# Second attention loop: bank 7's uses placed anew, output projection tile by tile, last pair normalised one step later

## The chip, the cores and the metric

One program runs on one core of a Trainium2 chip. The metric is the device time of one execution in microseconds (us); three runs of the kernel before have a median of 2976.36 us (2973.28 to 2980.1). Engines: TensorE (PE) for matrix products and transposes, VectorE (DVE), ScalarE (ACT), GpSimd (POOL), and SyncE (SP), whose queue issues the DMAs.

## The reference

`reference()` is a model of two layers on x of shape (8, 512, 256), each an attention and a mixture of experts with a residual sum and a normalisation behind each. The change lies in layer 1's attention and router:

```python
q = _apply_rope((x @ Wq.T).reshape(B, S, 16, 16).transpose(0, 2, 1, 3), cos, sin)   # k likewise, v without rope
scores = q @ k^T / sqrt(16), causal; attn = softmax(scores); out = attn @ v
y = out.transpose(0, 2, 1, 3).reshape(B, S, 256) @ Wo.T
x = layernorm(x + y)
logits = h @ router_w.T; probs = softmax(logits)          # 64 experts
top_vals, top_idx = top_k(probs, 8); top_vals /= top_vals.sum()
comb = zeros(T, 64) with top_vals at top_idx; gate of the shared expert = sigmoid(h @ shared_expert_gate_w.T)
```

The experts behind it read `comb` transposed (the share) from DRAM.

## The kernel before

The program runs five stages in a row: layer 0's attention, layer 0's experts, `attend_and_route` (layer 1's attention and router), and layer 1's experts. Only `attend_and_route` (L1228 to L1994) is touched. All tensors lie transposed as the products need them, fp32 or fp32r (a value split into a high and a low part, with three products for one).

Work is by batch b (8 of 512 tokens), by step p (4 in a batch, one for each group g of 4 heads) and by fill f (12 in a step). `over_batches` writes the order for every engine: batches 0, 1 and 7 are written out, batches 2 to 6 are a hardware loop, and two more steps (b = 8) end the attention of batch 7. Each engine runs its own `step` with the same p and f, in order; semaphores alone tie them together. 48 fills are one batch.

In each fill PE makes two things. `score` computes the scores of group p of batch b into banks 0 to 2 of PSUM in turn, and DVE's `maxima` (L1829) takes the masked row maxima; fill f on PE waits for the maxima of fill f - 3. `score_T` computes the transposed scores of the group two steps older, with the peaks as a 49th row, into banks 3 to 5; ACT's `exps` (L1709) takes the exponentials, POOL masks them, and `weigh` (L1506) multiplies them with v into bank 6 (at fills 1, 5, 9 and 10). ACT copies the weighed group out at fill 1, SP moves the sums and the rows (`pack`), DVE takes reciprocals, SP stores them and loads them spread over the partitions (`store_recip`, `spread_recip`), and DVE's `normalised` (L1845) scales a pair of groups in attnT.

Everything else that PE writes goes through one bank, SHARED = 7, one use after the other, each waiting until DVE or ACT has read the last: the row of peaks of a group (`peak_rows` L1491, read by ACT's `copy_peaks` L1715), the projections of the next batch's q and k in four halves (`project` L1516, read by DVE's `products` L1815, then `rotate` on POOL, `high_part` on ACT, `low_part` on DVE, `store_part` on SP), v in two halves (`values` L1523, `values_T` L1529, read by ACT), the output projection of the batch before in pairs of token tiles (`outputs` L1537, read by DVE's `sums` L1849, which also takes the normalisation's statistics; POOL's `norm_rstd_pool`, DVE's `results` L127), the result's transposes (`transposed` L1545, read by ACT L1749 and DVE's `low_results` L1862), the router's logits (`route_T` L1553, ACT's `copy_logits_T` L1736, `logits_back` L1559, DVE's `shift` L1877 to L1879, ACT's `exponentials`, DVE's `shares` L1884 to L1894) and the share (`comb_T` L1566, ACT's `copy_comb_T` L1745, SP's `store_share`). `shared_bank` in PE's block says at which fill each use stands, and with which wait; the `step` of ACT and DVE name the fills of the readers.

Before the change the outputs of b - 1 stand at fill 10 of step 2 and fill 0 of step 3, their transposes and the router's product in step 3, and logits, `shift` and `shares` in step 0 of the batch after.

SP's `step` issues, in this order: `pack`, `row_of_peaks`, `store_recip`, `spread_recip` and `load_stack` in each step; `store_part` in steps 1 and 2; `keep_result` last but one in step 3; `store_share` first in step 2. Each of its waits (`hold`) stops all that is behind it in the queue.

## Time and profile before

| | |
|---|---|
| median of 3 runs | 2976.36 us (2973.28 to 2980.1) |
| profiled execution | 2979.52 us, span 2977.8 us, mean granted clock 0.902 |
| PE busy | 2528.8 us (85%) |
| DVE, ACT, POOL busy | 1663.1 (56%), 1211.3 (41%), 635.3 (21%) us |
| the loop of `attend_and_route` | first score at 1166.9 us, last transposed score at 1797.2, next stage from 1842.8 |
| batches 0 to 7 (from first score to first score) | 55.95, 76.72, 78.52, 82.13, 81.83, 81.85, 81.49, 68.51 us |

The page's chain that ended last covers layer 1's experts alone (PE L971 22%, L984 11%), for it stops at the barrier between the stages; what bounds the loop is read from stage windows, from waits and from the timeline. Waits are given in us; "busy" of PE grows when the granted clock is at its lower level, since the same matmul then takes twice the time.

### The profile page before, as it was taken

What the parts mean: (1) busy time and instruction counts of PE and PEld (TensorE: products, weight loads), DVE (VectorE), ACT (ScalarE), POOL (GpSimd) and SP (SyncE); (2) the same over time, 40 slices, a digit from 0 to 9 for tenths busy, and PEclk for the clock granted to TensorE, in tenths of its full rate; (3) what the DMA queues carried; (4) which work ended last, traced back from release to release, by engine and by line L of the source; (5) the groups of instructions that cost most, each with busy time, mean ns of one, the idle gap of its engine ahead of it and who ended that gap; (6) DMA issues with size and microseconds to landing.
All of it is one profiled execution on the core that took longest, in us unless ns stands there. A gap on an engine that the chain in (4) does not pass through costs nothing. (4 is left out here: it accounts for less than half of the span.)

```text
span 2977.8 us, 42785 instructions
## 1 busy us (share of the span) xinstructions
PE 2528.8 (85%) x11856; PEld 1885.7 (63%) x11856; DVE 1663.1 (56%) x3822; ACT 1211.3 (41%) x2415; POOL 635.3 (21%) x785
## 2 busy tenths in 40 slices
PE   7788774799999994877777774999999999999997
PEld 5556553587878772443343333888788878887886
DVE  6776764466666765765555652444454454445444
ACT  3443441354545551543434442344333333333332
POOL 1112110000000001322222321333233323333332
PEclk9789896899999995877777776999999999999998
DMA  2000001654545444433334412433344334343332
GB/s 109 8 14 7 7 0 24 140 144 115 145 115 144 111 113 113 121 105 89 99 97 108 110 49 60 114 111 111 96 123 114 114 88 130 112 115 103 111 111 76
DMA packets 117342, 281.15 MB, mean 94 GB/s; under 512 B 23336, under 2 KB 24360, under 8 KB 116600
## 3 DMA queue, kind: packets, MB, share of 16 engines
q1 hardware_dynamic: 117240, 280.01, 35.2%
q8 instruction: 38, 0.62, 0.1%
q14 instruction: 64, 0.52, 0.1%
HBM read 237.19 MB, written 34.11 MB: 91 GB/s over the span
## 5 line engine op out<-in xcount | busy, mean ns | idle before, releaser
L1208 POOL TENSOR_TENSOR moe1e_scaled<-moe1e_silu,moe1e_share 128x512 f32<-128x512 f32 x256 | 332.2, 1297 | 717.7 <-ACT moe1e_silu L1069 717.7
L1116 DVE TENSOR_TENSOR moe1e_act<-ps,moe1e_scaled 128x512 f32<-128x512 f32 x264 | 182.5, 691 | 493.5 <-POOL moe1e_scaled L1208 493.5
L971 PE MATMUL ps<-xT_high,moe1e_guh 128*128 128x512 f32 (+1 forms) x1056 | 413.0, 391 | 17.9 <-DVE moe1e_gul L1103 16.6
L971 PE MATMUL ps<-xT_high,moe1e_gul 128*128 128x512 f32 (+1 forms) x1056 | 411.5, 390 | 0.0
L971 PE MATMUL ps<-xT_low,moe1e_guh 128*128 128x512 f32 (+1 forms) x1056 | 411.4, 390 | 0.0
L1085 ACT CAST moe1e_acth<-moe1e_act 128x512 fp32r<-128x512 f32 x264 | 164.1, 621 | 478.6 <-DVE moe1e_act L1116 478.6
L1829 DVE CUSTOM_DVE_ANT_0 ps<-ps,c_causal 128x384 f32<-128x384 f32 (+3 forms) x512 | 241.2, 513 | 190.0 <-PE ps L1471 183.8
L1709 ACT ACTIVATE c_probs<-ps 128x512 f32<-128x512 f32 (+1 forms) x384 | 193.3, 525 | 320.0 <-PE ps L1484 318.7
L971 PEld LDWEIGHTS ps<-xT_high,moe1e_guh 128*128 128x128 f32 x1056 | 198.6, 188 | 63.2 <-issue 19.0
L1069 ACT ACTIVATE moe1e_silu<-ps 128x512 f32<-128x512 f32 x264 | 157.9, 598 | 193.2 <-PE ps L971 193.2
L1126 DVE TENSOR_TENSOR moe1e_actl<-moe1e_act,moe1e_acth 128x512 fp32r<-128x512 f32 x264 | 181.8, 689 | 95.1 <-ACT moe1e_acth L1085 94.8
L971 PEld LDWEIGHTS ps<-xT_high,moe1e_gul 128*128 128x128 f32 x1056 | 198.5, 188 | 41.6
L971 PEld LDWEIGHTS ps<-xT_low,moe1e_guh 128*128 128x128 f32 x1056 | 198.7, 188 | 41.0
L984 PE MATMUL ps<-moe1e_acth,moe1e_dh 128*128 128x512 f32 x528 | 207.1, 392 | 9.8 <-DVE moe1e_z L1133 8.4
L984 PE MATMUL ps<-moe1e_actl,moe1e_dh 128*128 128x512 f32 x528 | 206.7, 392 | 0.0
L984 PE MATMUL ps<-moe1e_acth,moe1e_dl 128*128 128x512 f32 x528 | 206.6, 391 | 0.0
L1471 PE MATMUL ps<-c_k_stack,c_q_stack 48*128 48x384 f32 (+3 forms) x512 | 165.1, 420 | 45.4 <-DMA c_k_stack<-parts 21.9
L1471 PEld LDWEIGHTS ps<-c_k_stack,c_q_stack 48*128 48x128 f32 x512 | 95.2, 223 | 162.2 <-issue 96.3
L1126 DVE TENSOR_TENSOR moe0e_actl<-moe0e_act,moe0e_acth 128x512 fp32r<-128x512 f32 x192 | 137.8, 717 | 78.4 <-ACT moe0e_acth L1085 74.9
L1121 DVE TENSOR_TENSOR moe0e_act<-moe0e_silu,moe0e_share 128x512 f32<-128x512 f32 x184 | 127.1, 691 | 97.2 <-ACT moe0e_silu L1069 77.9
L971 PE MATMUL ps<-xT_high,moe0e_guh 128*128 (+1 forms) x384 | 153.5, 400 | 32.4 <-DVE moe0e_gul L1103 30.8
L1085 ACT CAST moe0e_acth<-moe0e_act 128x512 fp32r<-128x512 f32 x192 | 119.2, 621 | 119.7 <-DVE moe0e_act L1121 118.8
(255 smaller groups left out, 5128.0 us busy)
## 6 DMA issues: line engine op xcount, KB each, us to landing
moe1e_share<-share SPq DMA_DIRECT2D x256, 256.0 KB, 3.8
moe1e_raw<-in_units SPq DMA_DIRECT2D x128, 384.0 KB, 3.0
moe0e_share<-share SPq DMA_DIRECT2D x92, 512.0 KB
moe0e_raw<-in_units SPq DMA_DIRECT2D x92, 256.0 KB, 3.8
parts<-c_high SPq DMA_DIRECT2D x64, 256.0 KB, 3.3
c_q_stack<-parts SPq DMA_DIRECT2D x64, 192.0 KB, 3.5
c_k_stack<-parts SPq DMA_DIRECT2D x64, 192.0 KB, 4.3
parts<-c_low SPq DMA_DIRECT2D x32, 256.0 KB, 3.2
```

Of the source, the lines that this page charges most:

```text
L971: last = nc.tensor.matmul(ps[:, 2 * h + part, :], a, x[:, c, ds(blk * BLOCK + h * T, T)], start=c == 0 and n == 0, stop=c == DC - 1 and n ...
L984: last = nc.tensor.matmul(ps[:, 4 + 2 * c + h, :], a, x, start=i == 0 and n == 0, stop=i == U - 1 and n == 2)
L1069: nc.scalar.activation(silu[:, h, :], ps[:, 2 * h, :], ACT.Silu).then_inc(s.silu_ready, 1)
L1085: nc.scalar.copy(acth[:, k, h, :], act_all[:, k, h, :]).then_inc(s.act_hi, 1)
L1116: nc.vector.tensor_tensor(act_all[:, k, h, :], ps[:, 2 * h + 1, :], scaled[:, h, :], ALU.mult)\
L1121: nc.vector.tensor_tensor(act_all[:, k, h, :], silu[:, h, :], shares[:, T * h:T * h + T], ALU.mult)\
L1126: nc.vector.tensor_tensor(actl[:, k, h, :], act_all[:, k, h, :], acth[:, k, h, :].bitcast(F32), ALU.subtract)\
L1208: nc.gpsimd.tensor_tensor(scaled[:, h, :], silu[:, h, :], shares[:, T * h:T * h + T], ALU.mult)\
L1471: return nc.tensor.matmul(ps[:, f % 3, col:col + P * (qt + 1)], q_stack[row:row + 3 * HD, j, P * qt:P * qt + P], k_stack[row:row + 3 * HD, ...
L1709: nc.scalar.activation(probs[:, (g + n) % 2, i ^ 1, 0:SIZE[n]], ps[:, 3 + f % 3, 0:SIZE[n]], ACT.Exp, scale=SCALE1).then_inc(s.exp_done, 1)
L1829: last = nc.vector.tensor_tensor_reduce(out=ps[:, f % 3, col:col + width], in0=ps[:, f % 3, col:col + width], in1=causal[:, T - width:T], ...
```

## The change

The uses of bank 7 get other fills. PE: the row of peaks at fill 1 of each step instead of 2; projections at fill 11 of step 0, 3 and 10 of step 1, 3 of step 2; v's first half and its transposes at 7 and 8 of step 1, the second half at 7 and 9 of step 2; the outputs of b - 1 tile by tile at fills 3, 4, 6 and 7 of step 3; transposes, router product, logits and share of batch b - 2 at fills 3, 6 and 9 of step 0, fill 5 of step 1 and fill 5 of step 2. The readers on ACT and DVE and POOL's `rotate` and normalisation follow. `shares` moves to fill 0 of step 2. `normalised` of the second pair moves from fill 9 of step 2 to fill 0 of step 3. On SP, `keep_result` goes to the start of step 0, `store_share` behind the row of peaks in step 2, and the parts of step 1 behind `spread_recip`. The share of batch 6 is now made after the steps.

```diff
@@ -1416,8 +1416,8 @@
                     load_stack(0, g)
 
             def step(b, p, scored, weighed, last, more, routed):
-                if routed and p == 2:
-                    store_share(b - 2)
+                if routed and p == 0:
+                    keep_result(b - 2)
                 done = ((b, p - 3) if p == 3 else (b - 1, p + 1) if last else None)
                 if done:
                     pack(*done)
@@ -1426,19 +1426,15 @@
                         row_of_peaks(b, p - 1)
                 elif last:
                     row_of_peaks(b - 1, 3)
-                if more and p == 1:
-                    store_part(b + 1, 0)
+                if routed and p == 2:
+                    store_share(b - 2)
                 if done:
                     store_recip(*done)
-                if more and p == 1:
-                    store_part(b + 1, 1)
                 if done:
                     spread_recip(*done)
-                if more and p == 2:
-                    store_part(b + 1, 2)
-                    store_part(b + 1, 3)
-                if p == 3 and last:
-                    keep_result(b - 1)
+                if more and p in (1, 2):
+                    store_part(b + 1, 2 * p - 2)
+                    store_part(b + 1, 2 * p - 1)
                 if weighed and scored:
                     tb, tg = weighed
                     if p < 2 or more:
@@ -1529,14 +1525,13 @@
                     last = nc.tensor.transpose(ps[:, SHARED, P * kt:P * kt + P], vT[:, P * kt:P * kt + P], ident[:])
                 last.then_inc(s.vT_ready, 1)
 
-            def outputs(b, pair):
+            def output(b, qt):
                 pe.wait_ge(s.attn_ready, 2 * (b + 1))
-                for t in range(2):
-                    at = P * (2 * pair + t)
-                    for c in range(G // 2):
-                        last = nc.tensor.matmul(ps[:, SHARED, D * t:D * t + D], attnT[:, c, at:at + P], wo[:, c, :],
-                                                start=c == 0, stop=c == G // 2 - 1)
-                last.then_inc(s.y_ready, 1)
+                for c in range(G // 2):
+                    last = nc.tensor.matmul(ps[:, SHARED, D * (qt % 2):D * (qt % 2) + D], attnT[:, c, P * qt:P * qt + P],
+                                            wo[:, c, :], start=c == 0, stop=c == G // 2 - 1)
+                if qt % 2:
+                    last.then_inc(s.y_ready, 1)
 
             def transposed(b, i):
                 pe.wait_ge(s.xn_ready, QT * (b + 1))
@@ -1569,75 +1564,89 @@
             def shared_bank(b, p, f, scored, last, more, routed):
 
                 if p == 0:
...
+                    if f == 1 and last:
+                        if routed:
+                            pe.wait_ge(s.z_ready, QT * (b - 1))
                         peak_rows(b - 1, 3)
...
+                    if f == 3 and routed:
+                        pe.wait_ge(s.peaks_copied, group(b, 0))
+                        transposed(b - 2, 0)
+                    if f == 6 and routed:
+                        pe.wait_ge(s.xT_lo, 2 * b - 3)
+                        transposed(b - 2, 1)
+                    if f == 9 and routed:
+                        route_T(b - 2)
+                    if f == 11 and more:
+                        if routed:
+                            pe.wait_ge(s.lt_copied, b - 1)
+                        else:
+                            wait(pe, s.peaks_copied, group(b, 0))
                         project(b + 1, 0, 0, SHARED)
...
+                elif p == 1:
+                    if f == 1 and scored:
+                        if more:
+                            pe.wait_ge(s.proj_read, 4 * b + 5)
+                        else:
+                            pe.wait_ge(s.lt_copied, b - 1)
+                        peak_rows(b, 0)
+                    if f == 3 and more:
+                        pe.wait_ge(s.peaks_copied, group(b, 1))
                         project(b + 1, 0, 1, SHARED)
...
+                    if f == 5 and routed:
                         if more:
                             pe.wait_ge(s.proj_read, 4 * b + 6)
+                        elif scored:
+                            pe.wait_ge(s.peaks_copied, group(b, 1))
+                        logits_back(b - 2)
+                    if f == 7 and scored:
+                        if routed:
+                            pe.wait_ge(s.l_copied, b - 1)
                         else:
...
+                            pe.wait_ge(s.proj_read, 4 * b + 6)
                         values(b, 0)
...
+                    if f == 8 and scored:
                         values_T(b, 0)
...
+                    if f == 10 and more:
                         pe.wait_ge(s.v_copied, 2 * b + 1)
...
                         project(b + 1, 1, 0, SHARED)
...
+                elif p == 2:
+                    if f == 1:
+                        if more:
+                            pe.wait_ge(s.proj_read, 4 * b + 7)
+                        else:
+                            pe.wait_ge(s.v_copied, 2 * b + 1)
+                        peak_rows(b, 1)
+                    if f == 3 and more:
+                        pe.wait_ge(s.peaks_copied, group(b, 2))
                         project(b + 1, 1, 1, SHARED)
...
+                    if f == 5 and routed:
                         if more:
                             pe.wait_ge(s.proj_read, 4 * b + 8)
                         else:
...
+                            pe.wait_ge(s.peaks_copied, group(b, 2))
                         comb_T(b - 2)
...
+                    if f == 7:
                         if routed:
                             pe.wait_ge(s.combT_copied, b - 1)
...
+                        else:
                             pe.wait_ge(s.proj_read, 4 * b + 8)
...
                         values(b, 1)
...
+                    if f == 9:
                         values_T(b, 1)
...
+                else:
+                    if f == 1:
                         pe.wait_ge(s.v_copied, 2 * b + 2)
...
+                        peak_rows(b, 2)
+                    if f == 3 and last:
+                        pe.wait_ge(s.peaks_copied, group(b, 3))
+                        output(b - 1, 0)
+                    if f == 4 and last:
+                        output(b - 1, 1)
+                    if f == 6 and last:
                         pe.wait_ge(s.z_ready, QT * b - 2)
...
+                        output(b - 1, 2)
                     if f == 7 and last:
...
+                        output(b - 1, 3)
 
             def step(b, p, scored, weighed, last, more, routed):
                 for f in range(FILLS):
@@ -1677,11 +1686,13 @@
 
             def after():
                 weigh(B - 1, G - 1, 2)
+                pe.wait_ge(s.l_copied, B - 1)
+                comb_T(B - 2)
                 pe.wait_ge(s.combT_copied, B - 1)
-                for i in range(2):
-                    if i:
+                for qt in range(QT):
+                    if qt == 2:
                         pe.wait_ge(s.z_ready, QT * (B - 1) + 2)
-                    outputs(B - 1, i)
+                    output(B - 1, qt)
                 pe.wait_ge(s.z_ready, QT * B)
                 for i in range(2):
                     if i:
@@ -1761,24 +1772,24 @@
                         copy_peaks(b, p - 1)
                     if f == 2 and p == 0 and last:
                         copy_peaks(b - 1, 3)
...
+                    if routed and p == 0 and f in (3, 6):
+                        transposed(b - 2, f // 3 - 1)
+                    if routed and p == 0 and f == 9:
+                        copy_logits_T(b - 2)
+                    if scored and p == 1 and f == 7:
                         values(b, 0)
...
+                    if more and p in (1, 2) and f in (7, 8):
+                        high_part(b + 1, 2 * (p - 1) + f - 7)
+                    if scored and p == 1 and f == 9:
                         values_T(b, 0)
...
+                    if routed and p == 1 and f == 10:
+                        exponentials(b - 2)
+                    if routed and p == 2 and f == 5:
+                        copy_comb_T(b - 2)
+                    if p == 2 and f == 8:
                         values(b, 1, b - 1 if routed else None)
...
+                    if p == 2 and f == 10:
                         values_T(b, 1)
...
 
             def before():
                 for i, loaded in enumerate(w_loaded):
@@ -1793,6 +1804,7 @@
 
             def after():
                 copy_weighed(B - 1, G - 1)
+                copy_comb_T(B - 2)
                 for i in range(2):
                     transposed(B - 1, i)
                 act.wait_ge(s.share_stored, 16 * (B - 1))
@@ -1897,31 +1909,31 @@
                 for f in range(FILLS):
                     if scored:
                         maxima(b, p, f)
...
+                    if routed and p == 0 and f in (4, 7):
+                        low_results(b - 2, f // 3 - 1)
+                    if more and (p, f) in ((0, 11), (1, 4)):
+                        products(b + 1, 0, p, SHARED)
+                    if f == 6 and p == 3:
+                        reciprocals(b, 0)
+                    elif f == 6 and last:
+                        reciprocals(b - 1, p + 1)
+                    if routed and p == 1 and f == 6:
                         shift(b - 2)
...
+                    if more and p in (1, 2) and f in (8, 9):
+                        low_part(b + 1, 2 * (p - 1) + f - 8)
+                    if more and (p, f) in ((1, 11), (2, 4)):
+                        products(b + 1, 1, p - 1, SHARED)
+                    if routed and p == 2 and f == 0:
                         shares(b - 2)
...
                     if last:
                         if p == 1 and f == 3:
                             normalised(b - 1, 0)
...
+                        if p == 3 and f == 0:
                             normalised(b - 1, 1)
...
+                        if p == 3 and f in (5, 8):
+                            sums(b - 1, f // 3 - 1)
+                        if p == 3 and f == 11:
                             results(b - 1)
...
 
             def before():
                 nc.vector.memset(nb.power[:], -0.5).then_inc(s.consts_set, 1)
@@ -1946,6 +1958,7 @@
                         low_part(0, 2 * q + j)
 
             def after():
+                shares(B - 2)
                 reciprocals(B - 1, G - 1)
                 normalised(B - 1, 1)
                 for pair in range(2):
@@ -1981,10 +1994,10 @@
                 for f in range(FILLS):
                     if weighed:
                         mask_fill(*weighed, f)
-                    if last and p == 3 and f == 3:
+                    if last and p == 3 and f == 9:
                         norm_rstd_pool(nc, pool, s, nb, QT, b - 1)
-                    if more and p < 2 and f >= 10:
-                        rotate(b + 1, 2 * p + f - 10)
+                    if more and p in (1, 2) and f in (5, 6):
+                        rotate(b + 1, 2 * (p - 1) + f - 5)
 
             def before():
                 pool.wait_ge(s.consts_set, 6)
```

## Rows read from the trace of the kernel before

**Rows 1.** Stage windows by batch: length; PE, PEld, DVE, ACT, POOL busy; clock; DMA; GB/s.
```profile
1222.85:1299.57 76.72, 58.92 (x349) 31.17 (x348) 46.25 (x162) 32.34 (x66) 22.91 (x55) 0.77 0.42 107
1299.57:1378.09 78.52, 59.40 (x357) 31.97 (x356) 50.63 (x183) 33.25 (x70) 23.12 (x54) 0.80 0.39 105
1378.09:1460.22 82.13, 59.48 (x358) 32.39 (x356) 50.65 (x183) 33.41 (x70) 23.12 (x54) 0.79 0.37 100
...
1623.90:1705.39 81.49, 62.65 (x357) 32.65 (x356) 50.77 (x183) 33.70 (x70) 23.82 (x54) 0.75 0.37 100
1705.39:1773.90 68.51, 51.73 (x333) 26.62 (x331) 42.97 (x171) 30.83 (x66) 17.35 (x50) 0.80 0.26 63
```

**Rows 2.** Stage windows of the four steps of batch 4, and their sum.
```profile
1460.22:1480.26 20.04, 15.26 (x93) 8.34 (x92) 11.92 (x50) 7.84 (x17) 5.22 (x13) 0.83 0.22 55
1480.26:1499.17 18.91, 15.69 (x92) 8.00 (x91) 14.78 (x48) 8.99 (x18) 7.13 (x14) 0.73 0.48 128
1499.17:1519.11 19.94, 13.52 (x90) 7.59 (x88) 9.79 (x36) 9.05 (x19) 6.36 (x14) 0.86 0.54 152
1519.11:1542.05 22.94, 17.19 (x94) 9.22 (x92) 14.13 (x49) 7.91 (x16) 5.13 (x14) 0.68 0.27 70
sum 81.83, PE 61.66 PEld 33.15 DVE 50.63 ACT 33.79 POOL 23.83; mean PE 15.41 PEld 8.29 DVE 12.66 ACT 8.45 POOL 5.96
```

**Rows 3.** Waits of PE in batch 4: who waited for whom, total us, times, longest.
```profile
PE ps L1537 <- DVE c_attnT L1845: 4.0, 1, 4.0
PE ps L1491 <- DVE c_shifted L1879: 3.3, 1, 3.3
...
PE ps L1545 <- DVE xT_low L1862: 1.9, 1, 1.9
```

**Rows 4.** Timeline of DVE in step 2: start, us, line, what [idle before <- releaser].
```profile
1514.20 0.69 DVE L1845 TENSOR_TENSOR c_attnT<-c_attnT,c_spread 128x512 f32<-128x512 f32 x1 [4.10 <-DMA c_spread<-recips]
```

**Rows 5.** Timeline of SP's queue in step 2.
```profile
1504.56 0.29 SPq L1367 DMA_DIRECT2D peaks<-c_peaks  x1
1507.16 1.51 SPq L1371 DMA_DIRECT2D c_q_stack<-peaks  x2
1508.86 0.38 SPq L1388 DMA_DIRECT2D recips<-c_recip  x1
1510.45 0.64 SPq L1398 DMA_DIRECT2D c_spread<-recips  x1
...
1519.70 0.89 SPq L1361 DMA_DIRECT2D c_q_stack<-parts  x2
```

**Rows 6.** Timeline of DVE at the loop's back edge (L1322), batch 3 to 4.
```profile
1460.56 0.43 DVE L1829 CUSTOM_DVE_ANT_0 ps<-ps,c_causal 128x256 f32<-128x256 f32 x1 [2.31 <-PE ps L1471]
...
1463.97 0.70 DVE L1829 CUSTOM_DVE_ANT_0 ps<-ps,c_causal 128x512 f32<-128x512 f32 x1 [2.91 <-PE ps L1471]
```

**Rows 7.** Timeline of PE: first matmul of a projection, and the score behind it.
```profile
1474.53 0.50 PE L1516 MATMUL ps<-xT_high,c_wh 128*128 x1 [0.38 <-DVE c_prod L1815]
...
1476.12 0.39 PE L1471 MATMUL ps<-c_k_stack,c_q_stack 48*128 48x256 f32 x1
```

**Rows 8.** Groups of DVE instructions in batch 4: count | busy us, mean ns | idle before.
```profile
L1829 DVE CUSTOM_DVE_ANT_0 ps<-ps,c_causal 128x128 f32<-128x128 f32 (+2 forms) x64 | 30.3, 513 | 25.5 <-PE ps L1471 24.9 <-issue 0.2
...
L1815 DVE TENSOR_TENSOR c_prod<-ps,c_rope 128x512 f32<-128x512 f32 x8 | 5.1, 682 | 0.0
...
L1862 DVE TENSOR_TENSOR xT_low<-ps,xT_high 128x512 f32 x2 | 1.4, 688 | 0.0
```

**Rows 9.** Timeline of DVE: first and last instruction of `shares` in batch 4.
```profile
1478.58 0.60 DVE L1884 MAX8 c_top<-c_expd 128x8 f32<-128x64 f32 x4
...
1483.18 0.20 DVE L1894 RECIPROCAL c_comb<-c_gates 128x8 f32<-128x8 f32 x1
```

**Rows 10.** Stage windows of single steps: batch 1 step 1, batch 7 step 1, last step.
```profile
1239.30:1253.00 13.70, 11.35 (x86) 5.89 (x85) 11.48 (x39) 8.83 (x19) 5.95 (x14) 1.00 0.57 135
...
1721.80:1733.30 11.50, 8.57 (x78) 4.30 (x78) 8.51 (x34) 7.49 (x16) 4.32 (x12) 1.00 0.41 85
...
1784.30:1797.20 12.90, 11.05 (x56) 4.58 (x52) 0.95 (x2) 6.06 (x13) 4.17 (x13) 0.50 0.10 32
```

More of the change, by code:

```diff
@@ L1571, in shared_bank @@
                 if p == 0:
-                    if f == 0 and routed:
-                        logits_back(b - 2)
-                    if f == 2 and routed:
-                        pe.wait_ge(s.l_copied, b - 1)
-                    if f == 2 and last:
-                        peak_rows(b - 1, 3)
-                    if f == 4 and more:
-                        wait(pe, s.peaks_copied, group(b, 0))
-                        project(b + 1, 0, 0, SHARED)
-                    if f == 7 and more:
-                        pe.wait_ge(s.proj_read, 4 * b + 5)
+                    if f == 1 and last:
+                        if routed:
+                            pe.wait_ge(s.z_ready, QT * (b - 1))
+                        peak_rows(b - 1, 3)
@@ L1583, in shared_bank @@
                         project(b + 1, 0, 1, SHARED)
-                    if f == 10 and scored:
+                    if f == 5 and routed:
                         if more:
                             pe.wait_ge(s.proj_read, 4 * b + 6)
+                        elif scored:
[4 more added lines that the diff above has]
+                            pe.wait_ge(s.l_copied, b - 1)
@@ L1598, in shared_bank @@
                         project(b + 1, 1, 0, SHARED)
-                    if f == 7 and more:
-                        pe.wait_ge(s.proj_read, 4 * b + 7)
+                elif p == 2:
[7 more added lines that the diff above has]
+                        pe.wait_ge(s.peaks_copied, group(b, 2))
@@ L1601, in shared_bank @@
                         project(b + 1, 1, 1, SHARED)
-                    if f == 10 and routed:
+                    if f == 5 and routed:
                         if more:
```

65 lines of the change are left out of this document (removed).

## The prediction

> **What bounds the kernel now.** Stage windows come first. The loop that the diff touches runs eight batches; batches 3 to 6 take 82.13 to 81.49 us each, mean 81.8, and in them TensorE (PE) is busy some 60 us, VectorE (DVE) 50.7, ScalarE (ACT) 33.5, at a granted clock of 0.75 to 0.81, which is a mixture of the two levels 1.2 and 2.4 GHz [rows 1]. No engine is full: about 20 us of each batch are waits of PE, and part of its busy time is slow only because it waited. The same view by step shows where: the four steps of batch 4 take 20.04, 18.91, 19.94 and 22.94 us, and the last has the lowest clock, 0.68 [rows 2].
>
> The list of waits of PE in that batch names the places [rows 3]: 4.0 us for the normalised attnT (L1845) ahead of the output projection, 3.3 us for DVE's `shifted` ahead of the row of peaks, 1.9 us for xT_low between the two transposes. What the list doesn't sum up is that a wait holds both streams, since PE is in order: scores, transposed scores and the uses of bank 7 share one queue.
>
> The first wait is a chain. In step 2 DVE stands 4.10 us ahead of L1845 [rows 4]. The SP queue shows why [rows 5]: the reciprocal's store goes out at 1508.86, behind the two loads of peaks at 1507.16 that waited for the store of peaks at 1504.56; `spread` is issued at 1510.45, and DVE goes on at 1514.20. With the maxima of fill 10 queued behind L1845 on DVE, the scores of fill 11 on PE come late too. The second wait sits at the loop's back edge: DVE's last maximum of batch 3 starts at 1460.56, its next one at 1463.97, idle 2.91 us, though PE's step began at 1460.22; then `shift` has to read the bank before PE may reuse it [rows 2, 6].
>
> **The change part by part.** It adds no arithmetic and removes none: the same matmuls, copies and DMAs, the output pair split into two halves of the same eight matmuls, with y_ready still once per pair. So the sum is one of waits. Times below are counted from a step's first score. I follow, for one batch of the loop, who releases whom, with durations of rows: a projection 1.59 us at the high clock (1474.53 to 1476.12) [rows 7], the maxima of a step 30.3/4 = 7.6 us, a pair of products 5.1/4 = 1.3, a 128x512 subtraction, copy or scaling 0.7 or less [rows 8], `shares` 1478.58 to 1483.38 = 4.8 [rows 9]. Smaller pieces are estimates from the same rows: a group of four transposes 0.6, an ACT copy with its handshake 0.7, the projection of one token tile 0.9.
>
> *Step 3.* L1845 moves from fill 9 of step 2 to fill 0 of step 3. The reciprocal is now at fill 6 of step 2 (about 13 us in), and the same store and spread (1508.86 to 1514.20, 5.3 us) end near 18.5 us, when step 2 ends: the 4.1 us are covered. The cover gone (a step 2 of 15 us), 3 us come back. Then output tiles 0 and 1 at fills 3 and 4 (done at 6.4 us), DVE's sum after fill 5 at 8.7, tiles 2 and 3 to 10.8, second sum and statistics to 14.5. PE is free earlier but needs the maxima of fill 9 for the next step's first score: 15 us. `results` is now last in the step on DVE, ahead of the jump. I take 16, with ends 15 and 17 (output tiles at the low clock).
>
> *Step 0.* `shift` and `shares` leave DVE here, low_results and one pair of products stay or come. The jump stays, and `results` (1.5 us, an estimate from four 128x256 operations) now runs just before it, so DVE's first maximum ends about 6.6 us into the step: 0.8 last maxima, 1.9 results with its wait, 3.1 jump, 0.8. PE has three fills of scores ahead and the row of peaks, some 2.4 us, then stands at fill 3: about 4.2 us, against 3.3 before. This stall is not removed but grows. After it: transpose, copy, subtraction twice, the router at fill 9, its copy, a projection at fill 11. At the high clock 17 us, at the low one 20.5; I take 19, nearer the middle since such a stall lies in batch 4's step 0 too, whose row shows 0.83 [rows 2].
>
> A rule speaks of that jump: the Trainium skill, page Advanced Engine Details and Errata, section Control Flow Timing, puts a compare-and-branch at about 108 ns. DVE's 2.91 us of idle time contradict that here, so far as what follows the branch belongs to it; by the page's figure each of four batches would be about 3 us shorter, by the row nothing is gained. I go by the row.
>
> *Step 1.* It becomes the fullest for bank 7: peaks, projection, logits, values, their transposes, another projection. Each next one waits for a reader of the last: products at 7.8 us release the logits, `shift` at 11.2 the values, their copy the transposes at 13.5, the copy into v at 15.6 the projection, which ends at 17.2. Thus 17.5 at the high clock, 20.5 at the low, I take 18.5; before it was 18.91, with the 4.8 us of `shares` in it. The cost of more uses is what eats that gain.
>
> *Step 2.* `shares` is now at fill 0. PE has the peaks and a projection to do in the meantime (to 5.5 us), then waits for the maxima of fill 1 until about 7.5: 2 us of stall. Products end at 11.3, comb_T and its copy at 12.6, values 14.1, copy 16, transposes 16.5, end 17.5. Ends 17.5 and 19.5, I take 18.5.
>
> Sum 16 + 19 + 18.5 + 18.5 = 72.0 a batch, from 66.9 to 77.5; DVE's own sum, 50.7 busy + 2.9, lies below. Against 81.8 that is 9.8 less (14.9 to 4.3); times four batches 39 (60 to 17). Batch 2 has no jump before it: 8 less. Batch 1, which took 76.7 [rows 1] and loses the output chain's stall from both its long steps: 15 less (16 to 8). Batch 7, without projections, 68.51: 7 less (10 to 2). The T-only steps and the end: `shares` of batch 6 now falls behind the last scores, ahead of SP's store_share and hence of the last pack; 4.8 us, mostly beside the last weighing: 2 more (0 to 5). Batch 0: 0. Together 39 + 8 + 15 + 7 - 2 = 67.
>
> The SP queue gets one new wait. pack(b, 0) holds for the outputs of b - 1, which now end at fill 7 of step 3 and not in its first fill; behind it stand the row of peaks, the reciprocal's store and the next stack. From the store of peaks at 1504.56 to the issue of its loads is 2.6 us [rows 5]; with issue and landing the peaks arrive some 7.5 us after the outputs, at 18.3 of step 3, while PE wants them at 15. PE then stands 3 us at the next step's first fill, but DVE's maxima start only at 20.9 anyway: it costs nothing as long as `results` and jump last longer. Likewise the loads of the next batch's stack, at 1519.70 before [rows 5], go out about 5 us later in step 3 and still have some 3.5 us to spare.
>
> **The rivals.** (a) The clock rises: PE's work per batch is 61.66 us at 0.77 [rows 2], 47.5 at full. With 11 us of idle time and a clock of 0.85 a batch takes 67, total gain about 93 us: 2887. For it: two steps of like work, at 1239.30 and 1721.80, ran wholly at 1.00, in 13.70 and 11.50 us [rows 10]. Against: both lack the router's work.
>
> The Trainium skill, page TensorE: Matmul & The Clock Gate, section What's actually happening, says that throttling is the default state and activity releases it; those two steps agree, and it is this rival's rule.
>
> (b) The handshakes bind: every step at its slow end, 77.5. Gain 17 + 4 + 8 + 2 - 5 = 26: 2953. For it: the step at 1784.30 stayed at 0.50 throughout [rows 10]. (c) Nothing: the output stall only moves to step 3's start, because spread lands late behind store_share, and step 0's stall grows by as much: 2976. Against it: 5.3 us of cover as counted.
>
> (d) Slower: the many short waits hold PE at the low clock for most of a batch. With idle 11 us and 47.5 us of work, a batch equals today's 81.8 at a clock of 0.67 and is longer below that; at 0.60 it takes 90, +8 a batch, with five such batches and smaller losses beside them about +35: 3011. For it: 0.68 in step 3 today; against: whole batches stood at 0.75 or more with longer waits.
>
> **How the numbers follow.** The profiled execution took 2979.52 us, 1.7 around its span; the median shown is 2976.36, 3.2 lower. 2979.5 - 67 = 2912.5, less 3.2: 2909. Chances: forecast 0.56 (its own ends 2885 to 2940), (a) 0.14, (b) 0.14, (c) 0.07, (d) 0.09. The range 2878 to 2953 leaves out (c), (d) and a little of (a). A difference under 0.2% (6 us) can't be told from none: faster 0.84, within 0.06, slower 0.10.
>
> **What would show it.** Batches of 70 to 74 us in the stage windows; no wait of PE over 1.5 us for L1845; a wait of about 4 us at fill 3 of step 0, released by L1829, right behind `results` and the jump; DVE's `shares` in step 2 with PE idle some 2 us after the projection; peaks landing late, but no longer step 0 for it. Wrong if the mean clock falls under 0.67, if L1845 still waits for `spread` 3 us, or if the time before 1160 or after the loop moves.

## The result: 15 us faster, where 67 were forecast

The changed kernel takes 2958.61 us (median of six runs, 2953.87 to 2966.38), the kernel before 2973.61 beside it: a ratio of 0.995, interval 0.9933 to 0.9967. Timed once more on another chip it gave 2952.71 against 2977.67, a ratio of 0.9922 (0.9896 to 0.9947). So it is faster, by 15 to 25 us; the forecast was 2909, from 2878 to 2953.

The profiled execution took 2963.02 us, its span 2961.3. The stage windows by batch answer [rows 1] (start and end, length, busy times of PE, PEld, DVE, ACT and POOL, granted clock, DMA share, GB/s); batch 1 is first, batches 2 to 6 follow, batch 7 is last:

```profile
1231.49:1300.06 68.57, 56.40 (x333) 28.89 (x333) 44.64 (x162) 31.46 (x64) 24.09 (x55) 0.79 0.43 110
1300.06:1378.29 78.23, 62.12 (x354) 32.14 (x355) 49.84 (x184) 33.99 (x70) 23.82 (x54) 0.77 0.42 105
1378.29:1454.32 76.03, 59.46 (x355) 31.02 (x356) 48.88 (x180) 33.92 (x70) 23.50 (x54) 0.81 0.42 107
...
1528.24:1607.02 78.78, 62.92 (x354) 32.36 (x355) 51.25 (x189) 34.10 (x70) 24.70 (x57) 0.76 0.40 104
...
1683.19:1752.83 69.64, 56.81 (x330) 27.88 (x331) 43.59 (x174) 31.99 (x66) 17.88 (x51) 0.70 0.28 62
```

Batches 3 to 6 average 76.2 us, 5.6 less than before, where 9.8 were forecast. PE's busy time is what it was, some 60 us; its idle time fell from 20.2 us in batch 4 (81.83 - 61.66, [rows 2]) to 16 in batch 5 (78.78 - 62.92), not to the 11 that the prediction counts with. The steps of batch 5, as [rows 2]:

```profile
1528.24:1548.50 20.26, 19.04 (x88) 8.96 (x88) 10.70 (x41) 8.69 (x17) 4.75 (x15) 0.55 0.35 87
1548.50:1567.57 19.07, 14.62 (x95) 8.15 (x96) 12.57 (x41) 8.77 (x19) 6.95 (x13) 0.91 0.30 78
1567.57:1586.90 19.33, 14.36 (x90) 7.80 (x90) 14.15 (x56) 9.00 (x19) 6.75 (x13) 0.82 0.50 126
1586.90:1607.02 20.12, 14.90 (x86) 7.45 (x85) 13.83 (x52) 7.64 (x16) 6.24 (x16) 0.77 0.45 124
```

What PE waited for in the whole loop, first before and then after (who waited for whom, total us, times, longest):

```profile
PE ps L1537 <- DVE c_attnT L1845: 25.1, 7, 4.9
...
PE ps L1491 <- DVE c_shifted L1879: 16.1, 6, 3.9
PE ps L1545 <- DVE xT_low L1862: 13.5, 7, 2.1
```

```profile
PE ps L1467 <- DVE c_row_max L1841: 21.1, 20, 4.4
PE ps L1467 <- DMA c_q_stack<-peaks: 19.0, 6, 3.8
PE ps L1512 <- ACT c_peaks L1726: 12.3, 13, 1.0
PE ps L1519 <- DVE c_shifted L1891: 11.4, 6, 2.0
...
PE ps L1480 <- DMA c_q_stack<-peaks: 3.7, 1, 3.7
```

The three waits of before have gone or shrunk as forecast: attnT and xT_low are no longer in the list, and the use of the bank behind `shift` (now `values`, L1519) waits 11.4 us for it instead of 16.1. A new one stands there: 22.7 us, in seven waits, for the peaks that SP loads (L1371). SP's queue at the end of batch 5 shows it:

```profile
1595.24 0.64 SPq L1380 DMA_DIRECT2D c_moved<-c_weighed  x1
1601.16 0.54 SPq L1384 DMA_DIRECT2D c_attnT<-c_weighed  x1
1602.04 0.31 SPq L1367 DMA_DIRECT2D peaks<-c_peaks  x1
1604.02 1.52 SPq L1371 DMA_DIRECT2D c_q_stack<-peaks  x2
```

The pack's second half stands from 1595.24 to 1601.16, held for the last output product; the row of peaks is queued behind it. On PE the wait of the step's first transposed scores for these peaks stands ahead of its first scores too, so both streams stop. In PE's timeline (start, us, line, what, idle before it and its releaser) this is the first row, the second is the wait for `shift`:

```profile
1607.02 0.79 PE L1467 MATMUL ps<-c_k_stack,c_q_stack 48*128 48x512 f32 x1 [3.76 <-DMA c_q_stack<-peaks]
...
1559.91 0.58 PE L1519 MATMUL ps<-xT_high,c_wh 128*128 x1 [1.95 <-DVE c_shifted L1891]
1560.28 0.63 PE L1519 MATMUL ps<-xT_low,c_wh 128*128 x1
```

Behind the 1.95 us of idle time the products last 0.63 us; ahead of it, in the projection at 1553.01, a product of this form lasts 0.39. The granted clock is 1.00 there (the level of 2.4 GHz) and 0.55 in the 2.6 us behind the wait, mostly the level of 1.2 GHz. DVE's timeline says why `shift` is late: the maxima of fill 6 stand ahead of it, and these need scores that PE makes after the logits.

```profile
1557.86 0.56 DVE L1841 CUSTOM_DVE_ANT_0 ps<-ps,c_causal 128x384 f32<-128x384 f32 x1 [0.35 <-PE ps L1467]
...
1558.76 0.36 DVE L1889 TENSOR_REDUCE c_peak<-ps 128x4 f32<-128x256 f32 x1
...
1559.35 0.41 DVE L1891 TENSOR_TENSOR c_shifted<-ps,c_peak 128x256 f32<-128x256 f32 x1
```

### The profile page after: what moved, and what is told of

Its sections match the earlier page's. It is cut to its first block and busy times, and to the rows that moved or that the text cites. A ratio compares the mean times of both kernels' runs of the same rounds, so it can differ in the third digit from the quotient of the medians.

```text
span 2961.3 us, 42816 instructions
## 1 busy us (share of the span) xinstructions
PE 2541.1 (86%) x11856; PEld 1883.4 (64%) x11856; DVE 1655.2 (56%) x3822; ACT 1214.4 (41%) x2415; POOL 639.4 (22%) x785
## 5 line engine op out<-in xcount | busy, mean ns | idle before, releaser
L971 PE MATMUL ps<-xT_high,moe0e_guh 128*128 (+1 forms) x384 | 153.6, 400 | 32.4 <-DVE moe0e_gul L1103 30.8
L1480 PE MATMUL ps<-c_q_stack,c_k_stack 49*128 49x128 f32 (+3 forms) x512 | 168.7, 431 | 4.6 <-DMA c_q_stack<-peaks 3.7
```

Of the source, the lines that this page charges most:

```text
L971: last = nc.tensor.matmul(ps[:, 2 * h + part, :], a, x[:, c, ds(blk * BLOCK + h * T, T)], start=c == 0 and n == 0, stop=c == DC - 1 and n ...
L1480: return nc.tensor.matmul(ps[:, 3 + f % 3, col:col + T - P * kt], k_stack[rows, j, P * kt:P * kt + P], q_stack[rows, j, P * kt:T], start=T ...
```

## The experiments

Theory A says that SP's wait at the start of step 0 and the low clock behind it hold the missing gain. Theory B says that bank 7's serial uses and DVE's jump bind, so that one wait gives way to the next. Each kernel is the changed one with the edit shown; ratios are to the kernel before on the same chip.

**The row of peaks ahead of the held pack.** In step 3 SP issues the sums of the pack, then the row of peaks, then the pack's held half. It was timed twice, on two chips.

```diff
-                if done:
+                if done and p == 3:
+                    pack_sums(*done)
+                    row_of_peaks(b, 2)
+                    pack_rows(*done)
+                elif done:
                     pack(*done)
```

> The changed kernel, with one edit on SP: in step 3 the row of peaks is issued between the two DMAs of the pack, so that it no longer stands behind the pack's wait for the outputs of the batch before. Theory A (that wait is what kept most of the gain: PE stands 2.3 to 3.8 us for the peaks at the start of step 0, and runs the step at a clock of 0.55 to 0.57 after it): no wait of PE for the DMA of the peaks is left, step 0 of batches 3 to 6 falls from 18.9 us to 16 or less, step 3 from 18.0 to 16, the batch from 76.2 to 72, the loop by 20 to 30 us against the changed kernel (about 2935). Theory B (the uses of bank 7 and DVE's jump bind, one wait only gives way to the next): PE then stands at fill 3 of step 0 for DVE's first maxima instead; the batch falls by 1 us or less, the time by at most 6 us (2953 or more).

> The first mend alone (row of peaks ahead of the held pack in step 3) again, beside the shift alone on the same chip: Theory A: clearly faster than the shift alone. Theory B: the shift alone is at least as fast. If the two losses are separate, the ratios of the two single edits to the kernel before, each taken against 0.992 to 0.995 for the changed kernel, multiply to about 0.984.

Measured: 2945.8, ratio 0.9886 (0.9869 to 0.9903), and 2947.17, 0.9898 (0.9884 to 0.9912). The wait for the peaks has left the list. PE's waits of the second run:

```profile
PE ps L1478 <- DVE c_row_max L1852: 35.0, 28, 3.3
...
PE ps L1530 <- DVE c_shifted L1902: 11.4, 6, 2.0
```

The wait for DVE's maxima grew from 21.1 to 35.0 us: more than half of the 22.7 came back there. Six of these waits stand where those for the peaks stood, at the first score of step 0, 1.4 to 2.0 us each. They end with the maximum of fill 9 of step 3, which DVE reaches only behind its second sum and the statistics; `results` comes later. At the start of batch 5 of the second run, DVE and then PE:

```profile
1510.21 0.69 DVE L1872 TENSOR_TENSOR c_prod<-ps,x_kept 128x512 f32<-128x512 f32 x1
...
1512.07 0.18 DVE L115 BATCH_NORM_AGGREGATE c_n_mv<-c_n_stats 128x2 f32<-128x6 f32 x1
1512.33 0.43 DVE L1852 CUSTOM_DVE_ANT_0 ps<-ps,c_causal 128x256 f32<-128x256 f32 x1
...
1513.08 0.49 PE L1478 MATMUL ps<-c_k_stack,c_q_stack 48*128 48x512 f32 x1 [2.00 <-DVE c_row_max L1852]
```

In the changed kernel that maximum lies under the wait for the peaks: ahead of batch 6 it starts at 1604.03 and takes 0.43 us, and PE goes on at 1607.02. With the 0.3 us that PE takes behind it in the rows above, an estimate by the start of each batch is that 0.3 to 2.3 us of a wait were paid, 8.7 of 19.0 us in batches 2 to 7.

Step 3 of batches 3 to 6 falls from 18.0 to 16.5 and 16.6 us in the two runs. But step 1 takes 21.5 and 21.6 us instead of 20.4, so that these batches gain only 0.3 to 0.6 us each (75.6 and 75.9 against 76.2). By the ratios the edit gives 11 to 15 us against the mean of the changed kernel's two timings, 0.9936; these two lie 8 us apart themselves. So the gain is less than A expected (20 to 30 us) and more than B allowed (6): A names a real loss, but not the main one.

**More work for PE while it waits.** Six throwaway products at fill 11 of step 3, ahead of the late peaks.

```diff
+                    if f == 11 and last:
+                        pe.wait_ge(s.z_ready, QT * b)
+                        for n in range(6):
+                            nc.tensor.matmul(ps[:, SHARED, :], wh[:, 0, n % 2, 0:P], ...)
```

> The changed kernel with six added 512-column products (thrown away) at the end of each step 3, in the time in which PE otherwise stands for the peaks; it adds work only to tell what the low clock behind that wait costs. If the idle time ahead of step 0 is what sets the low clock there (theory A's second half): the granted clock of step 0 rises from 0.55 to 0.57 to 0.8 or more, step 0 gets 2 to 3 us shorter, total 8 to 16 us below the changed kernel. If the clock is low for what lies in step 0 itself (theory B): clock of step 0 under 0.65, no change or up to 8 us longer by the added products.

Measured: 2949.46, ratio 0.9901 (0.9883 to 0.9919). The interval lies below that of the changed kernel's first timing and meets that of its second. Batches 3 to 6 took 77.2 us with the added work, 1.0 more than without, so the lower median is not a gain of these batches. The mean clock of step 0 rose from 0.62 to 0.85 over batches 3 to 6, and the step's mean did not move: 18.91 before the edit, 18.94 with it. The stage window of its step 0 in batch 5, and the waits in it:

```profile
1519.54:1537.84 18.30, 13.52 (x88) 6.77 (x88) 9.10 (x35) 8.25 (x17) 3.88 (x12) 0.91 0.40 96
```

```profile
DVE c_recip L1855 <- DMA c_moved<-c_weighed: 3.3, 1, 3.3
PE ps L1548 <- DVE xT_low L1879: 3.3, 1, 3.3
```

PE is busy 13.52 us at a clock of 0.91, against 19.04 at 0.55 in the changed kernel, and 3.6 of the 5.5 us of busy time came back as idle time: DVE stood 3.3 us for the moved sums, xT_low behind them on DVE came late, and PE's next transposes waited 3.3 us for it. The clock came out as A expected, the step as B did: over the four batches the low clock in step 0 lay over a chain that was as long.

**Two smaller places.** The outputs of step 3 in pairs again, at fills 4 and 7; and the second pair normalised at its old place, fill 9 of step 2.

```diff
-                    if f == 3 and last:
+                    if f == 4 and last:
                         pe.wait_ge(s.peaks_copied, group(b, 3))
                         output(b - 1, 0)
-                    if f == 4 and last:
                         output(b - 1, 1)
...
```

> One part of the change undone: output projection again by pairs (tiles 0 and 1 at fill 4, 2 and 3 at fill 7 of step 3), all else as changed. Theory A: the second y_ready comes no earlier, the peaks behind it neither; step 3 within 0.5 us of 18.0, total within 5 us of the changed kernel. Theory B (each long use of the bank holds back the scores behind it, so that DVE and ACT run dry): step 3 longer by 1 to 1.5 us, total 6 to 10 us more.

Measured: 2954.89, ratio 0.991 (0.9891 to 0.9928); batches 78.1 us. PE's wait for the peaks fell from 22.7 to 6.2 us and that for the maxima rose from 21.1 to 49.1: the waits mostly changed names. Step 3 took 16.9 us, less than either theory had it, and step 0 20.8 instead of 18.9. A gain or loss in time against the changed kernel is not shown.

```diff
-                        if p == 3 and f == 0:
+                        if p == 2 and f == 9:
                             normalised(b - 1, 1)
```

> One part of the change undone: the second pair is normalised again at fill 9 of step 2, all else as changed. Both theories: DVE reaches fill 9 about 17.5 us into step 2, the spread reciprocals land near 19, so DVE stands 1.5 to 3 us, the maxima of fills 10 and 11 and with them PE come late; step 2 longer by 1.5 to 3 us, total 10 to 20 us more than the changed kernel. If the move one step later gave nothing (the wait was gone by the other moves alone): within 4 us.

Measured: 2962.65, ratio 0.9948 (0.9932 to 0.9964); batches 78.3. DVE's wait for `spread` is back, 12.2 us in eight waits, longest 3.2. Step 2 took 19.3 us instead of 18.9, where 1.5 to 3 us more were expected. By the ratios the later normalisation is worth at most 8 us in time, not 10 to 20; against the changed kernel's first timing (0.995) nothing is shown.

**The changed kernel again**, beside the next three.

> The changed kernel itself, as the yardstick on the chip of the three runs beside it. It should repeat its 2958.6 us and its ratio of 0.995, and its profile a loop of 605 to 611 us with seven waits of PE for the peaks. If the loop length differs by more than 5 us from the first profile's 608.2, differences of that size between kernels say nothing.

Measured: 2952.71, ratio 0.9922. Its profiled execution took 2944.02 us, 19 less than the other one, with the same waits (peaks 18.8 + 3.6 us, `shift` 11.6). Its stage window of batch 5, beside 78.78 above:

```profile
1527.75:1599.55 71.80, 55.76 (x354) 28.60 (x355) 49.98 (x185) 33.85 (x70) 24.00 (x55) 0.88 0.44 114
```

The idle time is the same, 16.0 us (71.80 - 55.76). All of the 7 us lie in PE's busy time, at a clock of 0.88 instead of 0.76. The loop took 586.2 us, 22 less than in the first profile, so, as its expectation has it, a difference of that size between two single profiles says nothing. What follows therefore rests on medians and on steps that differ in every batch.

The wait for `shift` in step 1 is again 1.95 us, but the products behind it are not slow here:

```profile
1556.51 0.49 PE L1519 MATMUL ps<-xT_high,c_wh 128*128 x1 [1.95 <-DVE c_shifted L1891]
1556.84 0.40 PE L1519 MATMUL ps<-xT_low,c_wh 128*128 x1
```

The granted clock stays at 1.00 through this step, which takes 17.92 us. In the first profile it is low for some 3 us behind the same wait in batch 5 (step 1 of 19.07 us), and for over 8 us in batches 3 and 6 (21.65 and 21.64 us).

**DVE without the jump.** The first mend, with DVE's batches 2 to 6 written out.

```diff
-            with eng.Fori(2, B - 1) as b:
-                batch(b, True, True, True)
+            for b in range(2, B - 1):
+                batch(b, True, True, True)
```

> The kernel with the row of peaks issued early in step 3, and DVE's batches 2 to 6 written out instead of looped, so that DVE has no jump between batches; other engines as before. If the jump is what now holds step 0 (PE stands for DVE's first maxima there, 1.2 to 2 us idle on DVE): step 0 of batches 3 to 6 falls from 18.4 to 16.5 us or less, the batch from 75.6 by 2 us or more, the time by 6 to 12 us against the same kernel with the loop (2945.8). If the uses of bank 7 and SP's queue set the step anyway: DVE waits somewhere else in step 0 and the batch moves by less than 0.7 us, the time by less than 4.

Measured: 2946.82, ratio 0.9895 (0.9877 to 0.9913), that is the first mend's own time. On DVE's timeline the jump's place, in the changed kernel and then here (the last row of `results`, the first maximum behind it):

```profile
1528.56 1.38 DVE L127 TENSOR_SCALAR c_prod<-c_prod,c_n_mv,c_n_rstd 128x256 f32<-128x256 f32 x4
1531.71 0.70 DVE L1841 CUSTOM_DVE_ANT_0 ps<-ps,c_causal 128x512 f32<-128x512 f32 x1 [1.77 <-issue]
```

```profile
1517.74 1.41 DVE L127 TENSOR_SCALAR c_prod<-c_prod,c_n_mv,c_n_rstd 128x256 f32<-128x256 f32 x4 [0.16 <-POOL c_n_rstd L123]
1519.07 0.69 DVE L1856 CUSTOM_DVE_ANT_0 ps<-ps,c_causal 128x512 f32<-128x512 f32 x1
```

The idle time of 1.77 us is gone and no time went with it; step 0 of batches 3 to 6 took 19.7 us, not 16.5 or less. B's half about the jump falls. Beside it on the same chip the changed kernel took 2952.71 us, 6 more, with intervals that overlap.

**`shift` one fill earlier**, ahead of the maxima of fill 6: with the first mend, with both edits, and alone.

```diff
+                    if routed and p == 1 and f == 5:
+                        shift(b - 2)
...
-                    if routed and p == 1 and f == 6:
-                        shift(b - 2)
```

> The kernel with the row of peaks issued early in step 3, and DVE's shift one fill earlier (behind the maxima of fill 5 of step 1, not those of fill 6), so that PE gets bank 7 back for v sooner. If the serial uses of bank 7 in step 1 bind, by their waits and by the low clock that such a wait leaves: PE's wait for shift falls from 1.95 us to under 1, the clock of step 1 rises from 0.76, step 1 falls from 21.5 us to 19 to 20.5, total 5 to 15 us less than 2945.8. If the time only moves on to the next wait: step 1 within 0.5 us, total within 4.

> Row of peaks early, DVE written out and shift early together. If the two holds are independent, their gains add: 2945.8 less 10 to 25, so 2920 to 2936. If both only feed one cycle that something else sets (SP's queue in step 0, or the clock), the sum is no more than the larger of the two.

> The changed kernel with the shift of the logits one fill earlier on DVE in step 1 (fill 5 instead of 6), and nothing else: SP's held pack stays ahead of the row of peaks. Theory A (SP's late peaks and the low clock behind them are the main loss): PE's wait for the peaks at the start of step 0 stays at some 20 us in the loop, step 0 too, and the time falls by less than 8 us from the changed kernel's, ratio to the kernel before 0.991 or more. Theory B (bank 7's serial uses in step 1): the wait for the shift falls from 11.4 us to about 3, fill 7 of step 1 from some 5 us to 2.6 to 3.9, the time by 12 to 22 us, ratio 0.985 to 0.990; the two losses are separate and add up to what both edits together gave.

Measured: with the first mend 2925.53, ratio 0.9836 (0.9815 to 0.9856); with the written-out DVE too 2923.49, 0.9828 (0.9804 to 0.9852); alone 2938.41, 0.9865 (0.9846 to 0.9885). PE's wait for `shift` with the first mend, then alone:

```profile
PE ps L1530 <- DVE c_shifted L1902: 3.0, 5, 0.6
```

```profile
PE ps L1467 <- DMA c_q_stack<-peaks: 20.5, 6, 3.9
...
PE ps L1519 <- DVE c_shifted L1891: 3.0, 5, 0.6
```

The wait fell by 8.4 us, the time by 17 us with the first mend (0.9836 against 0.9892, the mean of its two runs), a little more than expected, and by about 21 alone (against 0.9936; 17 and 25 against the two timings). What the time lost beyond the wait is, by the steps, mostly PE's clock behind it. Step 1 of batch 5 without and with the edit, both with the first mend:

```profile
1530.97:1552.42 21.45, 16.99 (x96) 9.27 (x97) 12.58 (x41) 8.86 (x19) 6.96 (x13) 0.76 0.36 100
```

```profile
1526.43:1543.00 16.57, 13.25 (x97) 7.35 (x97) 12.46 (x41) 8.77 (x19) 6.88 (x13) 1.00 0.36 83
```

Of the 4.9 us, 3.7 are busy time and 1.1 idle time. The gain is there in every batch: step 1 of batches 3 to 6 took 16.5 to 17.9 us in all twelve of the three kernels with the early `shift`, and 17.9 to 22.1 in the sixteen of the changed kernel's and the first mend's two profiles each. So B's half about the bank holds: of the serial uses in step 1, the one behind `shift` was the largest single loss that an edit gave back. Alone, `shift` leaves SP's wait at 24.2 us (20.5, and 3.7 in another row) and is still 9 us below the first mend beside it on the same chip, with intervals that just touch. By the ratios the two losses are separate: 0.9865 times 0.9892 over 0.9936 is 0.982, and 0.9836 was measured for both, with an interval that includes it.

**`shift` one fill later.**

```diff
-                    if routed and p == 1 and f == 6:
+                    if routed and p == 1 and f == 7:
```

> The opposite edit on the changed kernel: the shift one fill later on DVE in step 1 (behind the maxima of fill 7 instead of fill 6). PE's products of the values in fill 7 wait for the shift, and the maxima of fill 7 are done first. Theory B: the wait for the shift grows by about the maxima of one fill, 0.6 to 0.9 us a batch, from 2.0 to 2.6 to 2.9 us, and with the same clock behind it a batch is 0.6 to 1.5 us longer: 4 to 9 us in all. Theory A: step 1 gets longer but the wait for the peaks shrinks by as much, time unchanged within 3 us.

Measured: 2956.6, ratio 0.9925 (0.9907 to 0.9942). The wait grew as said, to 15.9 us in six waits, longest 2.7, but those for the peaks fell to 15.5 us, and the time is that of the changed kernel. Step 1 took 22.4 us instead of 20.4, and steps 0, 2 and 3 gave 1.8 of it back. This run alone would have spoken for A's exchange of waits; the earlier `shift` shows that in the other direction there is none.

**The result's store behind the pack.** Both mends, and `keep_result` in step 0 behind `spread_recip`, since DVE waits for moved sums there.

```diff
-                if routed and p == 0:
-                    keep_result(b - 2)
...
                     spread_recip(*done)
+                if routed and p == 0:
+                    keep_result(b - 2)
```

> Both mends (row of peaks ahead of the held pack in step 3, shift at fill 5 of step 1) and one more: the store of the result of batch b-2 in step 0 goes out behind the pack, the reciprocals and the spread on SP instead of ahead of them. If what is left of step 0 (some 19.3 us with a low clock) is set by the sums that stand behind this store, step 0 falls to 18 or less and the time by 4 to 8 us below the two mends, near 2918. If step 0 is set by DVE's order over the transposes, the low parts and the router, nothing changes: 2923 to 2929, step 0 at 19 to 19.5.

Measured: 2936.99, ratio 0.9858 (0.9842 to 0.9874), no better than both mends without it and above both outcomes expected. DVE's waits for the moved sums fell from 13.0 to 7.3 us, and a new one stands in the list, for the same store:

```profile
DVE c_prod L1838 <- DMA x_kept<-c_prod: 9.5, 3, 3.9
```

The next batch's products write the tile that the store reads.

## Why the prediction was wrong

**What was right.** The waits of before: `spread` is covered in all eight batches (one wait of 3.07 us is left in the two steps behind them), attnT has left PE's list, `shares` cost step 2 a small stall (1.36 us of PE in batch 5, 2 forecast). The order of step 1 as well: logits at 8.3 us and values at 11.4 in batch 5, "7.8" and "11.2" in the forecast.

**Where the time is missing.** Means of batches 3 to 6 in us, by step. One execution each, so only differences that every batch repeats count:

| | step 0 | step 1 | step 2 | step 3 | batch |
|---|---|---|---|---|---|
| forecast | 19 | 18.5 | 18.5 | 16 | 72.0 |
| changed | 18.9 | 20.4 | 18.9 | 18.0 | 76.2 |
| changed, 2nd profile | 18.1 | 19.2 | 19.1 | 17.3 | 73.7 |
| row of peaks early, 2nd run | 18.4 | 21.6 | 19.2 | 16.6 | 75.9 |
| `shift` early alone | 17.8 | 17.8 | 19.3 | 18.8 | 73.7 |
| both mends | 19.3 | 17.2 | 18.8 | 16.4 | 71.7 |

Of the 4.2 us missing in the changed kernel, 2.0 lie in step 3 and 1.9 in step 1. Each edit brings its own step down, `shift` below the forecast and the row of peaks to within 0.6 us of it.

**The step that failed: "it costs nothing as long as `results` and jump last longer".** The prediction saw that the peaks would be late and priced this at zero. The waits were there, 2.3 to 3.8 us, 22.7 in the loop, and step 3 took 18.0 us where 16 were forecast; with the row of peaks issued early it took 16.4 to 16.6 in three profiles. On DVE the cover did hold: its idle time ahead of the first maximum of step 0 in batches 3 to 6 is 1.77 to 2.06 us, and 1.75 to 1.82 with that edit. What the prediction left out is the cost on PE itself, whose scores and transposed scores stop until the peaks land. PE's wait is covered only up to the maximum of fill 9, about half of it. The "4 us at fill 3 of step 0" never came: the longest wait for the maxima in batch 5 was 1.4. What the late peaks cost in time is less sure than what they cost step 3: 0.3 to 0.6 us a batch with `shift` late, 2.0 with `shift` early (73.7 to 71.7), 11 to 15 us by the ratios.

**The term that was mis-sized: step 1.** Taken at 18.5 between 17.5 at the high clock and 20.5 at the low; it took 20.4 on average in the first profile and 19.2 in the second. At a clock of 1.00 it took 17.92, at 0.76 up to 21.67. The uses of the bank were timed rightly, but the 2 us wait for `shift`, and the low clock that followed it in three of the four batches of the first profile, were not priced. One DVE operation one fill too late cost 17 to 21 us of the time.

**The batches around it.** Savings in us by the profiles, against the one of before:

| | forecast | changed | changed, 2nd profile | both mends |
|---|---|---|---|---|
| batch 0 | 0 | -3.2 | -1.1 | 0.3 |
| batch 1 | 15 | 8.2 | 10.8 | 13.6 |
| batch 2 | 8 | 0.3 | -0.2 | 6.5 |
| batches 3 to 6 | 39 | 22.4 | 32.4 | 40.5 |
| batch 7 | 7 | -1.1 | 5.7 | 8.2 |
| the two last steps | -2 | -3.8 | -2.9 | -4.4 |
| sum | 67 | 22.7 | 44.7 | 64.7 |

With the two waits mended each line is within 1.5 us of the forecast except the last; in the changed kernel 22 to 44 us are missing. The profile of both mends is the fastest of five executions: by its medians the gain is some 50 us of the 67. The column for the second profile says how much a single execution can differ: the same program, with the same waits, has a loop 22 us shorter. The two last steps are a term of their own: they lost 3 to 4 us, where 2 were forecast for `shares` of batch 6; no edit tested that part alone.

**The sum against the span.** The forecast for the profiled execution was 2912.5, it took 2963.0: 44.3 us of the 50.5 are the loop, 5.5 lie ahead of it, 0.7 behind it. The 5.5 are no effect of the change: the loop begins at 1166.9 us in the profile of before and at 1167.7 to 1174.6 in those of the other kernels, all with the first stages untouched.

**The rivals.** (b), the handshakes, at 77.5 a batch and 2953, is what happened within a few us, and it had a chance of 0.14. Its mechanism was half of the cause: the serial bank in step 1, which stood at its slow end, and beside it a wait on SP that it did not contain; steps 0 and 2 were not at their slow ends. (a) did not come: the clock of batches 3 to 6 stayed at 0.76 to 0.82 in the first profile; in the second two of them had 0.88 and took some 71.7 us, the forecast's length and not the 67 of (a). (c) did not come: attnT has left PE's list, and step 0 did not grow. (d) did not come either. The Trainium skill, page TensorE: Matmul & The Clock Gate, section What's actually happening, says that activity releases the throttle; the filled wait agrees, with the clock of step 0 up from 0.62 to 0.85. The step did not get shorter by it, as its chain was as long.

Three sums of the prediction are off. The times of (a) and (b) are counted from the profiled 2979.5 us; less 3.2, as the forecast is, they are 2883 and 2950. For (d), five batches at +8 us are already 40, not 35 with losses beside them. The low end of the batch is 15 + 17 + 17.5 + 17.5 = 67.0, not 66.9.

**What stays open.** Why one execution of the same kernel runs batch 5 at 0.88 and another at 0.76, and why the same 1.95 us wait is followed by the low clock in one batch and not in another, is not settled; no run varied the cause. Both mends' median, 2925.5, stays 16 us above 2909. Their profile, at 2920.8, is 8.3 above the 2912.5 forecast for it: 5.3 ahead of the loop, 2.3 in it, 0.7 behind. The rest is the 3.2 that the prediction takes off for the median, where this kernel's median lies 4.7 above its profile.

## What to carry to other kernels

When a transfer is priced as hidden because another engine is late anyway, write down both waits with their ends on one time axis, on every engine that stands in it, for the one that goes uncovers the other: here about half of the wait was paid. On a bank that is used serially, list for each use what stands ahead of its reader on the reader's engine, as one fill of order cost at least as much as a whole DMA wait. A wait on PE can have two prices, its length and the clock of the products behind it; where rows show both levels after such a wait, as here behind the same 1.95 us, both belong in the range, and one profile does not tell which to expect.

## What had not been expected of the hardware

- The same program's batch 5 took 78.78 us in one execution and 71.80 in another, with PE idle 16 us in both, at granted clocks of 0.76 and 0.88. Single executions of the changed kernel ran from 2939.24 to 2966.38 us.
- A higher clock need not shorten a step: 0.55 to 0.91 in step 0 of batch 5 took 5.5 us off PE's busy time, and 2.0 us off the step there; over four batches the mean stayed at 18.9.
- The idle time at DVE's jump was 2.91 us before [rows 6] and 1.77 after, with more work ahead of it; written out it is gone and nothing is gained. In that kernel's third fill behind it DVE waits 0.82 us for PE's scores, so part of the jump had been covered. The branch itself is not that time: DVE's COMPARE_BRANCH of this loop took 55 to 68 ns in both profiles. The Trainium skill, page Advanced Engine Details and Errata, section Control Flow Timing, has about 108 ns for a compare-and-branch, so these rows do not contradict it as the prediction had it; what fills the rest of the idle time is not shown.
